# Transposing half of the probability tiles by VectorE and DMA: two attention blocks on eight cores

## The chip, the cores and the metric

The kernel runs on the 8 cores of one Trainium2 chip. Each core holds 4 of the 32 images and never talks to another core. The metric is the device time in microseconds (us) of the slowest core. A core has five engines with a queue each: TensorE (PE; its weight loads are listed apart as PEld), VectorE (DVE), ScalarE (ACT), GpSimd (POOL) and SyncE (SP), which here issues the DMAs. Engines wait for one another by semaphores; each works through its queue in order.

## The reference

Two attention blocks follow one another on x of shape (32, 128, 32, 32): 128 channels, 1024 tokens per image. Biases and scales are left out of this sketch; block 0 normalises 32 groups of channels, block 1 eight.

```python
for block in (0, 1):
    hn   = group_norm(x)                     # per image
    q, k, v = Wq @ hn, Wk @ hn, Wv @ hn      # 128 x 1024 each
    attn = softmax(q.T @ k / sqrt(128))      # 1024 x 1024, over the last axis
    x    = x + Wo @ (v @ attn.T)
```

## The kernel before

**Work.** A core does eight steps (four images in block 0, then the same four in block 1), each in eight slots. In slot t of step a the scores of 128 queries (a tile) against all 1024 keys are made: six matmuls (L571 to L574). Every fp32 product is made from a high and a low part in the type fp32r: high x high, high x low, low x high. The first operand of a matmul, the stationary one, is loaded into the array ahead of it (LDWEIGHTS, 128 columns); the second streams through.

**The way of a tile.** VectorE adds a row term and takes the maximum (`maxima`, L766); ScalarE takes the exponential with the row sum (`exponentials`, L446); VectorE takes the reciprocal (L774); ScalarE or GpSimd scales the tile's rows (`divide`, L453, L365). `ACT_DIVIDES` (L39) maps a slot of ScalarE to the tile that it divides there; GpSimd divides the others. `probs` has two buffers of eight tiles, by the parity of the step.

**Transposes and products.** The product with v contracts over keys, so the probabilities must have keys on partitions. That is done in turns: a turn is one half of the queries (four tiles) and one quarter of the keys (two blocks of 128), eight 128x128 transposes by TensorE (`transposes`, L605: `probs` is the stationary operand, `identity` streams) into the two banks of `ps_trans`. ScalarE copies the high part out (`high_probs`, L437), VectorE subtracts to get the low part (`low_probs`, L783). In the next slot TensorE makes the six matmuls of the turn's products (L508 to L510) into `ps_out`. The turns of the first half of the queries stand in slots 6, 7 and, one step later, 0 and 1; those of the second half in slots 2 to 5 of that later step. So there are 64 turns. `trans_emptied` lets the next transposes and the products go on.

**The front of the next step.** While step a runs, the statistics, the normalised image `hn` (GpSimd L374), its high part (ScalarE L407) and low part (VectorE `low_hn`, L719), and the projections `q0`, `q1` (three matmuls each) and `v0` to `v2` (L537, fp32 with `ext_t` streaming and `hn` stationary, two passes for each of eight tiles) of step a + 1 are made. The tables `BEHIND_SCORES`, `BEHIND_TRANSPOSES` and `AT_END` (L60 to L74) say in which slot, and at which of three places in TensorE's slot, each comes; `start(f)` says at which slot the front of step f begins. VectorE and ScalarE take them in the slot behind (`made_before`).

**Output.** When half of the queries is done (slots 3 and 7), VectorE adds bias and residual (`output`, L793) into `between` (block 0) or `result` (block 1). SP loads all images at the start and stores `result` when it is done.

**Order.** No scheduler: each engine's `step` function writes its queue by hand. In a slot TensorE does scores, transposes, products; VectorE reciprocal, output, low parts of projections, statistics, `maxima`, `low_probs`; ScalarE high parts of projections, `divide`, `high_probs`, `exponentials`.

Of the kernel before, what the change touches and what calls it, by code (L numbers as in the profile page):

```python
# [38 lines left out]
ACT_DIVIDES = {0: 7, 1: 0, 4: 2, 6: 4, 7: 6}  # L39
# [11 lines left out]
def start(f):  # L51

    return 2 if f == 1 else 1
# [7 lines left out]
                 (0, 6): (1, "q0"), (0, 7): (1, "v0"), (1, 0): (1, "q1"), (1, 1): (1, "v1"), (1, 2): (1, "v2")}  # L61
BEHIND_TRANSPOSES = {}
AT_END = {}
for _f in range(1, STEPS):
    def _at(after_start, step=_f - 1):
        return step + (start(step + 1) + after_start) // TILES, (start(step + 1) + after_start) % TILES
    AT_END[_at(0)] = (_f, "mean")
    BEHIND_TRANSPOSES[_at(1)] = (_f, "var")
    if _f > 1:
        AT_END[_at(4)] = (_f, "q0")  # L70
        AT_END[_at(5)] = (_f, "v0")
        AT_END[_at(6)] = (_f, "q1")
        AT_END[_at(7)] = (_f, "v1")
        BEHIND_SCORES[_at(8)] = (_f, "v2")  # L74
# [16 lines left out]
Work = namedtuple("Work", "block source to ready stored")  # L91


def two_blocks(nc, x, weights, vectors, out):
    ctx = ExitStack()
    with ctx:
# [26 lines left out]
        between = [sb(f"between{i}", [P, N]) for i in range(IMAGES)]  # L123
        result = sb("result", [P, N])
# [7 lines left out]
        probs = [sb(f"probs{i}", [P, TILES, N]) for i in (0, 1)]  # L132
# [17 lines left out]
        ps_trans = ctx.enter_context(nc.psum_tensor("ps_trans", [P, N], F32))  # L150
        ps_front = ctx.enter_context(nc.psum_tensor("ps_front", [P, HALF], F32))
# [21 lines left out]

        trans_filled = sem("trans_filled")
# [44 lines left out]
        FIRST_BANK = {"var": 0, "q0": 1, "v0": 0, "v1": 1, "v2": 0}  # L219

        def trans_half(f, name):

            return FIRST_BANK.get(name) if f == 0 else None

        def bank(f, name):

            half = trans_half(f, name)
            return ps_front[:, :] if half is None else ps_trans[:, half * HALF:(half + 1) * HALF]

        def emptied_before(f, name):  # L230

            return max([i + 1 for i in range(use(f, name)) if trans_half(*ORDER[i]) == trans_half(f, name)], default=0)
# [13 lines left out]

        def turn(a, slot):
# [7 lines left out]
        def first(m):  # L255

            second_half = first_image_second_half_loaded if m == 0 else image_loaded[m]
            return Work(0, image[m], between[m], [(image_loaded[m], 16), (second_half, 16)], None)

        def second(m):  # L260

            return Work(1, between[m], result, [(out_done, 2 * m + 1), (out_done, 2 * m + 2)], 16 * m)
# [17 lines left out]
        def trans_banks(slot, now):  # L280

            return [ps_trans, *ps_scores][slot % 3] if now is None else ps_trans

        def made_before(a, slot):

            item = AT_END.get((a, slot - 1) if slot else (a - 1, TILES - 1))
            return item if item and item[1] != "mean" else None
# [23 lines left out]
        def _(sp):  # L311
# [10 lines left out]
            for m in range(IMAGES - 1):  # L322
                sp.wait_ge(out_done, 2 * (IMAGES + m + 1))
                sp.dma_start(results[m], result[:, :]).then_inc(result_stored, 16)
            for half in range(2):
                part = slice(half * HALF, (half + 1) * HALF)
                sp.wait_ge(out_done, 2 * STEPS - 1 + half)
                sp.dma_start(results[IMAGES - 1][:, part], result[:, part]).then_inc(result_stored, 16)
# [5 lines left out]
        def _(pool):  # L334
# [26 lines left out]
            def divide(n, parity, tile):  # L361
# [3 lines left out]
                pool.tensor_scalar(probs[parity][:, tile, :], probs[parity][:, tile, :],  # L365
# [3 lines left out]
            def normalised(f, source):  # L369

                pool.wait_ge(norm_ready, NORM * (f + 1))
                for half in range(2):
# [3 lines left out]

            def front(f, parity, work):
                reciprocal_spread(f)
                normalised(f, work.source)

            def step(a, parity, before, now, after):
                if after and a > 0:
                    reciprocal_spread(a + 1)
                if now:
                    for tile in POOL_DIVIDES:
                        divide(8 * a + tile, parity, tile)
# [480 lines left out]
```

## Time and profile before

| | |
|---|---|
| time, median of 3 runs | 294.27 us (294.12 to 294.83) |
| the profiled execution: time, span on its slowest core | 294.06 us, 292.4 us |
| spans of the eight cores | 290.7 to 292.4 us |
| busy: TensorE, VectorE, ScalarE, GpSimd | 279.1, 229.0, 215.3, 46.1 us |
| DMA | 5.00 MB, most of it in the first two of 40 slices |
| chain that ended last, by engine | TensorE 84%, ScalarE 6%, VectorE 5%, DMA 3% |

The span runs from the first to the last instruction of a core; the time has some 1.7 us more around it. Busy shares are means over the span: the first 40 us (loads, weights, step 0) and the last 20 us look different from the seven steps between. Busy times of matmuls overlap, as they are pipelined: what one costs is read from the chain of waits or from the distance of two starts.

### The profile page before, as it was taken

The page shows a single profiled execution, that of the slowest core. Times are in us where ns is not written, and L with a number is a line of the kernel's source. Part 1 is how long each engine was busy: PE and PEld are TensorE (multiplying, and loading weights), DVE is VectorE, ACT ScalarE, POOL GpSimd, SP SyncE. Part 2 cuts the span into 40 slices and gives each one's busy share as a digit, 9 for nine tenths or more (in the row PEclk, how much of TensorE's full clock was granted, in tenths as well). Part 3 has the DMA queues.
Part 4 walks back from the last instruction along what each step waited for, and adds up shares of the span by engine and source line. Part 5 has one row for each costly group of instructions (what it writes and reads, how often), then busy time and mean ns, then how long its engine had stood idle before and what let it go on. Part 6 is the DMA issues. An engine that isn't in the chain of part 4 may idle for free.

```text
span 292.4 us, 4345 instructions; the slowest of 8 cores (290.7 to 292.4 us)
## 1 busy us (share of the span) xinstructions
PE 279.1 (95%) x1538; PEld 234.7 (80%) x1538; DVE 229.0 (78%) x498; ACT 215.3 (74%) x355; POOL 46.1 (16%) x61
## 2 busy tenths in 40 slices
PE   6699789999999999999999999999999999999995
PEld 6677567788888888888888888888888888888883
DVE  2358848879889887979889787979889787787663
ACT  1227878688876897788876897778876898777841
POOL 3201410231004110231004110131004110111000
PEclk9669999999999999999999999999999999999999
DMA  6500000000000000000000000000100010000100
GB/s 169 190 2 1 0 0 0 3 0 0 2 1 2 0 0 0 2 0 3 1 0 1 2 0 0 2 0 3 72 1 2 0 55 17 2 1 0 74 36 36
DMA packets 1893, 5.00 MB, mean 17 GB/s; under 512 B 336, under 2 KB 336, under 8 KB 1872
## 3 DMA queue, kind: packets, MB, share of 16 engines
q1 hardware_dynamic: 1872, 4.73, 4.9%
q8 instruction: 12, 0.20, 0.3%
q14 instruction: 9, 0.07, 0.1%
HBM read 2.63 MB, written 2.10 MB: 16 GB/s over the span
## 4 chain that ended last, share of the span: by engine, by line
PE 84%; ACT 6%; DVE 5%; DMA 3%; issue 1%; SPq 1%; DVEq 0%
PE ps_trans L605 16%; PE ps_out L508 10%; PE ps_out L510 10%; PE ps_out L509 10%; PE ps_scores L571 9%; PE ps_scores L572 9%; PE ps_scores L574 9%; PE ps_front L537 4%; DMA w_raw<-in_weights 3%; ACT probs L446 2%; DVE ps_scores L766 2%; ACT probs L453 1%; PE ps_scores L605 1%; DVE probs_t_low L783 1%; PE ps_front L510 1%; PE ps_front L509 1%
## 5 line engine op out<-in xcount | busy, mean ns | idle before, releaser
L783 DVE TENSOR_TENSOR probs_t_low<-ps_trans,probs_t_high 128x512 fp32r<-128x512 f32 x120 | 77.0, 684 | 11.4 <-ACT probs_t_high L437 10.4
L766 DVE CUSTOM_DVE_ANT_0 ps_scores<-ps_scores,row_term 128x1024 f32<-128x1024 f32 x64 | 78.4, 1225 | 9.1 <-PE ps_scores L574 8.3
L437 ACT ACTIVATE probs_t_high<-ps_trans 128x512 fp32r<-128x512 f32 x120 | 65.0, 595 | 26.0 <-PE ps_trans L605 23.9
L446 ACT ACTIVATE probs<-ps_scores,neg_max 128x1024 f32<-128x1024 f32 x64 | 71.7, 1120 | 8.6 <-DVE neg_max L766 8.5
L605 PE MATMUL ps_trans<-identity,probs 128*128 128x128 f32 x480 | 62.6, 273 | 2.0 <-DVE probs_t_low L783 2.0
L605 PEld LDWEIGHTS ps_trans<-identity,probs 128*128 128x128 f32 x480 | 55.5, 140 | 9.6 <-DVE probs_t_low L783 2.9
L508 PE MATMUL ps_out<-probs_t_high,v_high 128*128 128x512 f32 x128 | 55.9, 437 | 0.0
L571 PE MATMUL ps_scores<-hn_s_high,g_high 128*128 128x512 f32 x128 | 52.9, 413 | 1.3 <-ACT probs L446 0.9
L572 PE MATMUL ps_scores<-hn_s_low,g_high 128*128 128x512 f32 x128 | 50.5, 394 | 0.0
L510 PE MATMUL ps_out<-probs_t_high,v_low 128*128 128x512 f32 x128 | 50.4, 394 | 0.0
L509 PE MATMUL ps_out<-probs_t_low,v_high 128*128 128x512 f32 x128 | 50.2, 392 | 0.0
L453 ACT ACTIVATE probs<-probs,inv_sum 128x1024 f32<-128x1024 f32 x40 | 45.8, 1146 | 0.8 <-DVE inv_sum L774 0.8
L365 POOL TENSOR_SCALAR probs<-probs,inv_sum 128x1024 f32<-128x1024 f32 x24 | 27.0, 1125 | 100.6 <-DVE inv_sum L774 100.6
L574 PE MATMUL ps_scores<-hn_s_high,g_low 128*128 128x512 f32 x128 | 39.7, 391 | 0.0
L571 PEld LDWEIGHTS ps_scores<-hn_s_high,g_high 128*128 128x128 f32 x128 | 24.3, 190 | 7.0 <-ACT probs L446 2.0
L510 PEld LDWEIGHTS ps_out<-probs_t_high,v_low 128*128 128x128 f32 x128 | 24.0, 188 | 5.7
L574 PEld LDWEIGHTS ps_scores<-hn_s_high,g_low 128*128 128x128 f32 x128 | 24.0, 188 | 5.5
L572 PEld LDWEIGHTS ps_scores<-hn_s_low,g_high 128*128 128x128 f32 x128 | 24.4, 191 | 4.5
L508 PEld LDWEIGHTS ps_out<-probs_t_high,v_high 128*128 128x128 f32 x128 | 24.2, 189 | 3.7 <-DVE probs_t_low L783 0.5
L509 PEld LDWEIGHTS ps_out<-probs_t_low,v_high 128*128 128x128 f32 x128 | 24.3, 190 | 2.9
L359 POOL TENSOR_TENSOR rstd<-var_eps,minus_half 128x1 f32<-128x1 f32 x8 | 4.4, 550 | 116.0 <-DVE var_eps L700 116.0
L417 ACT ACTIVATE v_high<-ps_front 128x384 fp32r<-128x384 f32 (+1 forms) x21 | 9.6, 456 | 13.4 <-PE ps_front L537 12.8
(104 smaller groups left out, 266.6 us busy)
## 6 DMA issues: line engine op xcount, KB each, us to landing
image<-in_x SPq DMA_DIRECT2D x3, 512.0 KB, 8.9
out<-result SPq DMA_DIRECT2D x3, 512.0 KB, 2.7
image<-in_x SPq DMA_DIRECT2D x2, 256.0 KB, 2.9
w_raw<-in_weights SPq DMA_DIRECT2D x2, 256.0 KB, 6.7
out<-result SPq DMA_DIRECT2D x2, 256.0 KB, 2.2
column<-in_vectors SPq DMA_DIRECT2D x1, 6.0 KB, 5.3
```

Source lines behind the costliest of these rows:

```text
L437: act.activation(probs_t[slot % 2][HIGH][:, part], trans_banks(slot, now)[:, part], ACT.Copy) \
L446: act.activation(probs[parity][:, tile, :], ps_scores[tile % 2][:, :], ACT.Exp, scale=-1.0, bias=neg_max[parity][:, tile:tile + 1], accum_ ...
L453: act.activation(probs[parity][:, tile, :], probs[parity][:, tile, :], ACT.Copy, scale=inv_sum[parity][:, tile:tile + 1]).then_inc(act_div ...
L508: pe.matmul(ps, stationary[HIGH], moving[HIGH], start=start, stop=False)
L509: pe.matmul(ps, stationary[HIGH], moving[LOW], start=False, stop=False)
L510: return pe.matmul(ps, stationary[LOW], moving[HIGH], start=False, stop=stop)
L571: pe.matmul(ps, queries[HIGH], hn_split[parity][HIGH][:, keys], start=True, stop=False)
L572: pe.matmul(ps, queries[HIGH], hn_split[parity][LOW][:, keys], start=False, stop=False)
L574: mm = pe.matmul(ps, queries[LOW], hn_split[parity][HIGH][:, keys], start=False, stop=True)
L605: mm = pe.transpose(trans_banks(slot, now)[:, at:at + P], probs[parity][:, 4 * half + j, key:key + P], identity[:, :])
L766: dve.tensor_tensor_reduce(out=ps_scores[tile % 2][:, :], in0=ps_scores[tile % 2][:, :], in1=row_term[parity][:, tile:tile + 1].broadcast_ ...
L783: dve.tensor_tensor(low_part[:, part], trans_banks(slot, now)[:, part], high_part[:, part].bitcast(F32), ALU.subtract).then_inc(trans_empt ...
```

## The change

Of each four tiles of a half, two (`MOVED`) no longer go through TensorE. VectorE transposes them in blocks of 32x32 (`make_blocks`), 28 instructions on 128x1024 in all. SP then moves block (query block, key block) to partition block (key block) with 16 DMAs per half, 64 KB each (`move_blocks`). ScalarE copies the high part from the moved blocks (`high_moved`), GpSimd subtracts to get the low part (`low_moved`). TensorE transposes the other two tiles: four transposes a turn instead of eight, into one bank; ScalarE and VectorE take one instruction of 512 elements for them instead of two. The first half of step 0 and the last half of step 7 (`WHOLLY_BY_PE`) stay with TensorE wholly: eight turns.

Tokens are now dealt out to tiles with a step of four inside a half (`tokens_of`), as queries and as keys, in scores, value projections and transposes. `probs` has one buffer (and two tiles `first_probs` for step 0), `ps_front` gets a second bank. `low_hn` moves to GpSimd. ScalarE divides three tiles a step instead of five, GpSimd five instead of three. The projections of a step move to other slots. The outputs are written over the images, without `between` and `result`.

```diff
-ACT_DIVIDES = {0: 7, 1: 0, 4: 2, 6: 4, 7: 6}
+MOVED = 2
+WHOLLY_BY_PE = ((0, 0), (STEPS - 1, HALVES - 1))
+ACT_DIVIDES = {0: 7, 4: 3, 5: 4}
...
-        probs = [sb(f"probs{i}", [P, TILES, N]) for i in (0, 1)]
+        probs = sb("probs", [P, TILES, N])
+        first_probs = sb("first_probs", [P, MOVED, N])
+        blocks = [sb(f"blocks{h}", [P, BLOCKS, TILES, MOVED * BLOCK]) for h in range(HALVES)]
+        moved = [sb(f"moved{h}", [P, BLOCKS, TILES, MOVED * BLOCK]) for h in range(HALVES)]
...
+        def tokens_of(operand, tile):
+            half, t = divmod(tile, QUARTER)
+            return operand[:, half * HALF:(half + 1) * HALF].rearrange("p (q t) -> p t q", t=QUARTER)[:, t]
+        def trans_bank():
+            return ps_trans[:, 0:2 * BY_PE * P].rearrange("p (i k q t) -> p (i k) q t", k=2, i=BLOCKS, q=BLOCK)
...
+        def by_query(quarter_):
+            return quarter_[:, :].rearrange("p (c q t) -> p c q t", q=BLOCK, t=QUARTER)
+        def by_pe(quarter_):
+            return by_query(quarter_)[:, :, :, MOVED:]
+        def by_dma(quarter_):
+            return by_query(quarter_)[:, :, :, 0:MOVED]
...
+        def first_half(a, slot):
+            return turn(a, slot) < QUARTER
+        def last_half(a, slot):
+            return a == STEPS and slot >= 2
...
+            def move_blocks(a, half):
+                sp.wait_ge(blocks_made, MOVED * (HALVES * a + half))
+                wait(sp, moved_low, moved_count(TILES * (a - 1) + QUARTER * half + QUARTER - 1))
+                for query_block in range(BLOCKS):
+                    for key_block in range(BLOCKS):
+                        sp.dma_start(moved[half][key_block * BLOCK:(key_block + 1) * BLOCK, query_block, :, :],
+                                     blocks[half][query_block * BLOCK:(query_block + 1) * BLOCK, key_block, :, :]) \
+                            .then_inc(blocks_moved[half], 16)
+            for a in range(STEPS):
+                for half in range(HALVES):
+                    if (a, half) not in WHOLLY_BY_PE:
+                        move_blocks(a, half)
+                if a > IMAGES:
+                    sp.wait_ge(out_done, 2 * a)
+                    sp.dma_start(results[a - 1 - IMAGES], image[a - 1 - IMAGES][:, :]).then_inc(result_stored, 16)
...
+            def low_hn(f, halves):
+                for half in halves:
+                    part = slice(half * HALF, (half + 1) * HALF)
+                    pool.wait_ge(hn_ready, 2 * f + half + 1)
+                    pool.wait_ge(hn_high_ready, 2 * f + half + 1)
+                    pool.tensor_tensor(hn_split[f % 2][LOW][:, part], hn[f % 2][:, part],
+                                       hn_split[f % 2][HIGH][:, part].bitcast(F32), ALU.subtract) \
+                        .then_inc(hn_low_ready, 1)
+            def low_moved(a, slot):
+                half, quarter, of_before = transposed(slot)
+                high_part, low_part = probs_t[slot % 2]
+                pool.wait_ge(moved_high, moved_count(turn(a, slot)))
+                pool.tensor_tensor(by_dma(low_part), moved_keys(half, quarter), by_dma(high_part).bitcast(F32),
+                                   ALU.subtract).then_inc(moved_low, 1)
...
             def step(a, parity, before, now, after):
+                for slot in range(TILES):
+                    since = slot - start(a + 1) if after else None
+                    last = (slot - 1) % TILES
+                    if last in POOL_DIVIDES and (now if slot else before):
+                        divide(8 * a + slot - 1, parity if slot else 1 - parity, last)
+                    by_dma_too = not first_half(a, slot) and not last_half(a, slot)
+                    if has_transposes(slot, before, now) and by_dma_too:
+                        low_moved(a, slot)
+                    if since == 1:
+                        reciprocal_spread(a + 1)
+                    if a == 0 and since == 2:
+                        normalised(a + 1, after.source, range(2))
+                    if a == 0 and since == 3:
+                        low_hn(a + 1, range(2))
+                    if a > 0 and since in (3, 4):
+                        low_hn(a + 1, (since - 3,))
+                    if a > 0 and since in (2, 3):
+                        normalised(a + 1, after.source, (since - 2,))
...
+                else:
+                    act.wait_ge(trans_filled, filled(turn(a, slot)))
+                    act.activation(by_pe(high_part), trans_bank(), ACT.Copy).then_inc(trans_high, 1)
+            def high_moved(a, slot):
+                half, quarter, of_before = transposed(slot)
                 wait(act, pv_done, turn(a, slot) - 1)
-                for i in range(2):
-                    part = slice(i * HALF, (i + 1) * HALF)
-                    act.wait_ge(trans_filled, 2 * turn(a, slot) + i + 1)
-                    act.activation(probs_t[slot % 2][HIGH][:, part], trans_banks(slot, now)[:, part], ACT.Copy) \
-                        .then_inc(trans_high, 1)
+                if quarter == 0:
+                    act.wait_ge(blocks_moved[half], moved_by_dma(half, a - 1 if of_before else a))
+                act.activation(by_dma(probs_t[slot % 2][HIGH]), moved_keys(half, quarter), ACT.Copy) \
+                    .then_inc(moved_high, 1)
...
-                        tokens = slice(tile * P, (tile + 1) * P)
-                        mm = pe.matmul(piece(bank(f, name), name)[:, tile - PIECES[name][0], :], hn[f % 2][:, tokens],
+                        mm = pe.matmul(piece(bank(f, name), name)[:, tile - PIECES[name][0], :],
+                                       tokens_of(hn[f % 2], tile),
...
-                queries = part(g[parity], slice(tile * P, (tile + 1) * P))
+                queries = [tokens_of(o, tile) for o in g[parity]]
...
+                else:
+                    pe.wait_ge(trans_emptied, filled(turn(a, slot) - 1))
+                    for k in range(2):
+                        for t in range(MOVED, QUARTER):
+                            to = trans_bank().rearrange("p (i k) q t -> p k t i q", k=2)[:, k, t - MOVED]
+                            mm = pe.transpose(to, tokens_of(probs[:, QUARTER * half + t, :], 2 * quarter + k),
+                                              identity[:, :])
+                    mm.then_inc(trans_filled, 1)
...
+                pe.wait_ge(trans_emptied, filled(turn(a, slot) - 1))
+                wait(pe, moved_low, moved_count(turn(a, slot) - 1))
                 for i in range(2):
-                    pe.wait_ge(trans_emptied, 2 * (turn(a, slot) - 1) + i + 1)
                     key = 2 * quarter + i
                     mm = split_product(ps_out[:, :], part(values, slice(key * P, (key + 1) * P)),
-                                       part(probs_t[done_in % 2], slice(i * HALF, (i + 1) * HALF)),
+                                       [of_keys(o, i) for o in probs_t[done_in % 2]],
                                        start=(key == 0), stop=(key == TILES - 1))
...
+                    if has_transposes(slot, before, now) and first_half(a, slot):
+                        transposes_whole(a, slot, 1)
...
+                else:
+                    dve.wait_ge(trans_high, filled(turn(a, slot)))
+                    dve.tensor_tensor(by_pe(low_part), trans_bank(), by_pe(high_part).bitcast(F32),
+                                      ALU.subtract).then_inc(trans_emptied, 1)
+            def make_blocks(a, tile):
+                half, t = divmod(tile, QUARTER)
+                if t == 0:
+                    wait(dve, blocks_moved[half], moved_by_dma(half, a - 1))
+                by_act, by_pool = scaled(tile + 1, a)
+                if tile in POOL_DIVIDES:
+                    dve.wait_ge(pool_divided, by_pool)
+                else:
+                    dve.wait_ge(act_divided, by_act)
+                to = blocks[half][:, :, :, :].rearrange("p i (h k) (q t) -> p t h i k q", h=HALVES, t=MOVED)[:, t]
+                dve.transpose(to, probs[:, tile, :].rearrange("p (h i k t) -> p h i t k", h=HALVES, i=BLOCKS,
+                                                              t=QUARTER)).then_inc(blocks_made, 1)
...
                 dve.wait_ge(pv_done, 8 * a + 4 * half + 4)
-                if half == 0 and work.block == 1:
-                    wait(dve, result_stored, work.stored)
                 part = slice(half * HALF, (half + 1) * HALF)
-                dve.scalar_tensor_tensor(work.to[:, part], ps_out[:, :], b_out[work.block][:, :],
+                dve.scalar_tensor_tensor(work.source[:, part], ps_out[:, :], b_out[work.block][:, :],
                                          work.source[:, part], ALU.add, ALU.add).then_inc(out_done, 1)
...
+                    if before and slot in (3, 7):
+                        output(slot // 4, a - 1, before)
...
-                    if before and slot in (3, 7):
-                        output(slot // 4, a - 1, before)
```

## Rows read from the trace of the kernel before

**Rows 1.** The page's first block: engine, busy us, share, instructions.
```profile
span 292.4 us, 4345 instructions; the slowest of 8 cores (290.7 to 292.4 us)
PE 279.1 (95%) x1538; PEld 234.7 (80%) x1538; DVE 229.0 (78%) x498; ACT 215.3 (74%) x355; POOL 46.1 (16%) x61
```

**Rows 2.** Busy time by stretch.
```profile
core 3: us, PE busy (x) PEld busy (x) DVE busy (x) ACT busy (x) POOL busy (x), PEclk, DMA share, GB/s
24.00:40.00 16.00, 12.32 (x62) 9.09 (x61) 11.96 (x31) 13.73 (x22) 5.43 (x6) 1.00 0.00 1
...
139.00:172.00 33.00, 32.96 (x188) 27.94 (x187) 28.32 (x62) 26.65 (x45) 5.42 (x6) 1.00 0.00 1
```

**Rows 3.** Chain of waits in order of time, one slot and projections: start, us, what.
```profile
156.59 0.23 PE ps_scores L571
...
157.98 0.87 PE ps_trans L605 x8
158.85 0.24 PE ps_out L508
...
160.23 0.23 PE ps_scores L571
...
167.53 0.23 PE ps_front L508
...
171.88 0.67 PE ps_front L537 x6
```

**Rows 4.** List of waits: total us, times, longest.
```profile
PE ps_trans L605 <- DVE probs_t_low L783: 2.0, 2, 1.4
```

**Rows 5.** Chain of waits in step 0.
```profile
25.24 1.04 ACT probs L453
...
33.52 1.04 ACT probs L453
```

**Rows 6.** Weight loads in order of time: start, us, line, operands.
```profile
149.94 0.91 PEld L605 LDWEIGHTS ps_trans<-identity,probs 128*128 128x128 f32 x8
150.82 0.19 PEld L508 LDWEIGHTS ps_out<-probs_t_high,v_high 128*128 128x128 f32 x1
```

**Rows 7.** Chain of waits, weight setup at the half clock.
```profile
13.47 0.43 PE ps_out L503 x2
```

**Rows 8.** Groups of VectorE: busy us, mean ns | idle before.
```profile
L766 DVE CUSTOM_DVE_ANT_0 ps_scores<-ps_scores,row_term 128x1024 f32<-128x1024 f32 x64 | 78.4, 1225 | 9.1 <-PE ps_scores L574 8.3
L783 DVE TENSOR_TENSOR probs_t_low<-ps_trans,probs_t_high 128x512 fp32r<-128x512 f32 x120 | 77.0, 684 | 11.4 <-ACT probs_t_high L437 10.4 <-DVE var_eps L700 1.0
L719 DVE TENSOR_TENSOR hn_s_low<-hn,hn_s_high 128x512 fp32r<-128x512 f32 x16 | 11.0, 726 | 0.4 <-ACT hn_s_high L407 0.4
L793 DVE SCALAR_TENSOR_TENSOR result<-ps_out,b_out,between 128x512 f32<-128x512 f32 x8 | 5.9, 739 | 1.5 <-PE ps_out L510 1.5
```

**Rows 9.** Groups of ScalarE.
```profile
L437 ACT ACTIVATE probs_t_high<-ps_trans 128x512 fp32r<-128x512 f32 x120 | 65.0, 595 | 26.0 <-PE ps_trans L605 23.9 <-PE ps_out L510 1.2
L453 ACT ACTIVATE probs<-probs,inv_sum 128x1024 f32<-128x1024 f32 x40 | 45.8, 1146 | 0.8 <-DVE inv_sum L774 0.8
L407 ACT ACTIVATE hn_s_high<-between,shift,gain 128x512 fp32r<-128x512 f32 x8 | 6.1, 820 | 0.0
```

**Rows 10.** Groups of GpSimd.
```profile
L365 POOL TENSOR_SCALAR probs<-probs,inv_sum 128x1024 f32<-128x1024 f32 x24 | 27.0, 1125 | 100.6 <-DVE inv_sum L774 100.6
L374 POOL TENSOR_SCALAR hn<-between,gain,shift 128x512 f32<-128x512 f32 x8 | 6.1, 763 | 1.5 <-DVE shift L711 1.5
```

**Rows 11.** SP's queue in order of time: start, us, line.
```profile
2.16 0.43 SPq L316 DMA_DIRECT2D column<-in_vectors  x1
2.63 0.43 SPq L317 DMA_DIRECT2D image<-in_x  x1
3.11 0.43 SPq L318 DMA_DIRECT2D w_raw<-in_weights  x1
```

**Rows 12.** DMA issues: count, KB each, us from issue to landing.
```profile
image<-in_x SPq DMA_DIRECT2D x3, 512.0 KB, 8.9
out<-result SPq DMA_DIRECT2D x3, 512.0 KB, 2.7
...
out<-result SPq DMA_DIRECT2D x2, 256.0 KB, 2.2
```

**Rows 13.** The page's second block: GB/s in 40 slices.
```profile
GB/s 169 190 2 1 0 0 0 3 0 0 2 1 2 0 0 0 2 0 3 1 0 1 2 0 0 2 0 3 72 1 2 0 55 17 2 1 0 74 36 36
```

More of the change, by code:

```diff
@@ L278, in has_products @@
             return (before is not None or slot >= 7) and (now is not None or slot < 7)
-        def trans_banks(slot, now):
-            return [ps_trans, *ps_scores][slot % 3] if now is None else ps_trans
         def made_before(a, slot):
-            item = AT_END.get((a, slot - 1) if slot else (a - 1, TILES - 1))
-            return item if item and item[1] != "mean" else None
+            last = (a, slot - 1) if slot else (a - 1, TILES - 1)
+            made = [at[last] for at in (BEHIND_TRANSPOSES, AT_END) if last in at and at[last][1] not in ("mean", "var")]
+            return made[0] if made else None
         def setup_bank(l):
@@ L381, in step @@
             def step(a, parity, before, now, after):
[L382 to L386, printed above, removed]
-                        if a == 0 and tile == POOL_DIVIDES[0]:
-                            reciprocal_spread(1)
-                        if after and tile == POOL_DIVIDES[0]:
-                            normalised(a + 1, after.source)
+                for slot in range(TILES):
[16 more added lines that the diff above has]
+                        normalised(a + 1, after.source, (since - 2,))
@@ L424, in front @@
                 setup(0)
-                normalised(f, work.source)
+                normalised(f, work.source, range(2))
                 setup(1)
@@ L467, in step @@
                     if a == 0 and slot == start(1) + 2:
-                        normalised(1, after.source)
+                        normalised(1, after.source, range(2))
                     tile = act_divides(slot, a, parity, before, now)
@@ L575, in scores, with transposes @@
                 mm.then_inc(scores_ready, 1)
-            def divided(tiles, a):
-                by_act = len([t for t in range(tiles) if t in ACT_DIVIDES.values()])
-                return len(ACT_DIVIDES) * a + by_act, len(POOL_DIVIDES) * a + tiles - by_act
-            def transposes(a, parity, slot, now):
+            def transposes(a, slot):
                 half, quarter, of_before = transposed(slot)
-                if of_before:
-                    parity = 1 - parity
                 if quarter == 0:
-                    by_act, by_pool = divided(4 * half + 4, a - 1 if of_before else a)
+                    by_act, by_pool = scaled(QUARTER * (half + 1), a - 1 if of_before else a)
                     pe.wait_ge(act_divided, by_act)
@@ L818, in step @@
                         low(name, f)
+                    tile = slot - 2
+                    if a == 0 and tile >= 0 and tile % QUARTER < MOVED and (a, tile // QUARTER) not in WHOLLY_BY_PE:
+                        make_blocks(a, tile)
                     if now and a > 0:
                         maxima(8 * a + slot, a, parity, slot)
+                        if since == 2:
+                            gain_and_shift(a + 1, after.block)
                     if since == 1:
@@ L823, in step @@
                     if has_transposes(slot, before, now):
-                        low_probs(a, slot, now)
-                    for half in range(2):
-                        if since == 3:
-                            low_hn(a + 1, half)
+                        low_probs(a, slot)
+                    tile = slot - 1
+                    if a > 0 and now and tile >= 0 and tile % QUARTER < MOVED and (a, tile // QUARTER) not in WHOLLY_BY_PE:
+                        make_blocks(a, tile)
             pipeline(front, step)
```

161 lines of the change are left out of this document (103 added, 58 removed).

## The prediction

> **What bounds the kernel now.** I read the page's first block, then the busy time by stretch, the chain of waits in order of time, the list of waits, and only then the groups of each engine. The reader is to see one thing in all of them: from 40 us on TensorE does not wait. It is busy 279.1 of 292.4 us [rows 1]; between 139 and 172 us it is busy 32.96 of 33.00 us at granted clock 1.00, VectorE 28.32, ScalarE 26.65 and GpSimd 5.42 [rows 2]. The chain there holds matmuls of TensorE end to end [rows 3]: six of the scores (156.59 to 157.98, 1.39 us), eight transposes (0.87), six of the products (158.85 to 160.23, 1.38), then the next scores. Every row after that repeats the pattern, with the projections put between: three matmuls of 0.23 for a query half, six or four pieces of 0.11 for values. A slot without projections is 3.64 us, and a step is 8 x 3.64 + 2 x 0.69 + 16 x 0.112 + about 0.5 for mean and variance = 32.8 us, so seven full steps are most of the span. All waits of the transposes for VectorE are 2.0 us in the whole execution [rows 4]. So one microsecond off TensorE in steps 1 to 7 is one off the end, until another engine's 28 us of 33 comes too near.
>
> Before 40 us it is different: TensorE is busy 12.32 of 16 us [rows 2], and the chain of step 0 goes through ScalarE, divisions of 1.04 us among it [rows 5].
>
> **TensorE's part of the change.** There are 64 turns (half, quarter) of eight transposes, 512 in all. The first four turns and the last four keep eight. The other 56 keep four, so 224 transposes go. What does one cost? Eight loads start at 149.94 and the next load, that of the products, at 150.82: 0.88 us, 0.110 each [rows 6]; the chain says 0.87, 0.109 each [rows 3]. A transpose streams only 128 columns, while the product's matmul streams 512 in 0.23: it is the weight load that fills the 0.109. Saved: 224 x 0.109 = 24.4 us, all of it between slot 2 of step 1 and slot 1 of step 8, where TensorE is the path. A step falls from 32.8 to 32.8 - 8 x 4 x 0.109 = 29.3 us.
>
> The diff does one more thing to TensorE which its title does not name: the stationary operands of scores, value projections and remaining transposes are now taken with a step of four elements (tokens_of). No row has a strided load. The low end of its price is nothing (0.109 a load, as now; it can't gain, as the same 128 columns are loaded). The high end is the slowest load-bound spacing in the trace, 0.43 us for two loads with one-column matmuls, 0.215 each, from the stretch at the half clock [rows 7]. I take nothing, as the full-clock row is the nearer one: same count, same type, same clock. The other end is a rival below. Scores can hide a load up to 0.23 behind the matmul in front; value pieces (0.112) and transposes can't.
>
> **The other engines, as sums.** VectorE: 56 subtractions fewer at 77.0 / 120 = 0.64 (-35.9); 14 low parts of the normalised image go to GpSimd at 0.69 (-9.6) [rows 8]; 28 block transposes of 128x1024 come. No row has one. The low end is the one pass over 1024 elements that it has, 1.22 [rows 8]; the high end is twice that, 2.45, as both its sides are strided. I take 1.22, from the same engine, size and type: +34.2. In a step: 28.3 - 8 x 0.64 - 2 x 0.69 + 4 x 1.22 = 26.7 us of 29.3, against 28.3 of 33 now. ScalarE: 16 divisions fewer at 1.146 (-18.3); 56 evictions from PSUM at 0.54 become 56 copies from SBUF at 0.76, by the row for 512 elements read from SBUF (+12.3) [rows 9]; in a step 26.65 - 2.3 + 1.8 = 26.1. GpSimd: 16 divisions more at 1.125 (+18); 70 subtractions with two inputs of 512. No row has these; low end 0.76 (one input of 512), high end 1.53 (twice that); I take 1.125, the row that reads 1024 elements [rows 10]: +79. GpSimd comes to 143 us, half the span. Its result is wanted by the products of the next slot: divide (1.1) and subtract (1.1) fit in a slot of 3.66; at 1.53 they still do. That hides GpSimd, and without this cover each slot would lose the excess.
>
> **The new queue.** SP issues 16 transfers of 64 KB per half, 224 in all. Issues start 0.47 us apart (2.16 to 2.63 to 3.11) [rows 11], so the last of 16 starts 7.05 us behind the first. Landing took 2.2 us for 256 KB and 2.7 for 512 KB at the end, so an estimate of 1.9 for 64 KB; the other end is the 8.9 of the images at the start [rows 12]. I take 1.9: nothing else is in flight here either. The last block of a half is made at the end of slot 2 or 6 and wanted by ScalarE's copy in slot 6 or 2: three slots, 11 us, against 9.0. Seen as a loop, one half's landing releases ScalarE's copy and eviction (0.76 + 0.54), VectorE's subtraction and block transpose (0.64 + 1.22), some 0.2 of hops, and then the next half's transfers: 3.4 + 9.0 = 12.4 us per half, against 14.7 that TensorE takes for a half. So it is hidden, with 2.3 us to spare. What stands behind it: ScalarE's in-order queue, so the eviction and the exponential of that slot, then scores two slots on. A late landing stops everything. The stores of results come behind a step's second 16 issues and before the next first 16 (one issue of 0.4): free.
>
> **Smaller edits.** Writing results over the images removes a wait that no row shows: nothing. ps_trans shrinks to one bank: a turn's transposes now wait for the one subtraction of the turn before, some 1.3 us ahead by the order on VectorE: nothing, but that slack is what VectorE's 26.7 of 29.3 can eat. In the first four turns the second four transposes stand behind the products and use the same bank: about 1 us a turn, +4 (0 to 6). ScalarE divides two tiles instead of four in step 0, on the chain there, at 1.04 [rows 5]: -2 (-2 to 0, as GpSimd may be late in its place). The eviction of an output half moves to the head of VectorE's slots 3 and 7, behind the block transpose of the slot before, and the products of that slot wait for it: scores and transposes take 1.39 + 0.44 us from a slot's start, while VectorE, which does maximum, subtraction and block transpose (1.22 + 0.64 + 1.22) from the end of the scores of the slot before, has the eviction (0.74, its two-input price for 512 [rows 8]) done some 0.3 us later than that. Two a step, seven steps: +4 (0 to 8).
>
> **The sum.** The profiled execution took 294.06 us (span 292.4). 294.06 - 24.4 + 4 - 2 + 4 = 275.7. The median shown is 294.27, 0.2 above, within the runs' spread: 276. This case spans 267 to 286. Chance 0.46.
>
> **Rivals.**
> (a) Strided loads cost double. Loads that can't be hidden are 288 transposes and 128 value pieces, 416; at 0.218 each that is 416 x 0.109 = +45.3, so 294.06 - 24.4 + 45.3 = 315 (300 to 322): the remaining four transposes cost what eight did, and the value pieces 14 us more. It decides from 24.4 / 416 = 0.059 us extra per load, 0.168 in all. For it: the transposes are load-bound, so any slowing shows at once. Against: the load's 128 columns in 0.109 are half the pace at which a matmul reads 512 in 0.23, so there may be room. Chance 0.27. The Trainium skill, Advanced Engine Details and Errata, section Memory Cachelines, says that SBUF is read in lines of 16 bytes, that two hits on a line are needed to absorb the latency, and that an access pattern with a new line for each element is slower; a step of four fp32 elements is just that. By that rule this rival, by the unstrided row the forecast; no row before can settle it.
> (b) VectorE becomes the bound, block transposes at 2.45: its step is 28.3 - 6.5 + 9.8 = 31.6 us, and its two late evictions of an output, 0.3 + 1.2 each, put TensorE's at 29.3 + 3.0 = 32.3. At 32.0, seven steps gain 5.6: 288 (281 to 293). For it: the diff strides both sides. Chance 0.10.
> (c) The transfers land late. With landing L the loop is 7.05 + L + 3.4 per half; over 14.7 from L = 4.2, and each microsecond more costs 14. The gain is gone at L = 4.2 + 18 / 14 = 5.5, and at the 8.9 of the start it would be 276 + 14 x 4.7 = 342. For it: 16 issues in a row on one queue, where no more than eight stood before. Against: 64 KB per 0.47 us is 139 GB/s, below the 169 and 190 of the first two slices [rows 13]. A middle value, L = 6, gives 301 (283 to 330). Chance 0.13, of it 0.04 still faster.
> (d) The transposes go and the time stays, because one of VectorE's, ScalarE's and GpSimd's new waits takes each slot back to 3.64 us: 294 (291 to 297). Against: no engine's sum is above 27 us a step. Chance 0.04, of it 0.01 faster and 0.03 the same.
>
> **The numbers.** The measurement tells about 0.3% (0.9 us) from no change. Faster: 0.46 + 0.10 + 0.04 + 0.01 = 0.61. Same: 0.03 + 0.01 from the edges of (c) = 0.04. Slower: 0.27 + 0.08 = 0.35. The range goes from the foot of the forecast, 267, to 316, the middle of (a); above it lie the upper half of (a) and the worst of (c), about 0.17.
>
> **What would show it.** After: 288 transposes, their spacing still 0.109 and the value pieces still 0.112 (0.2 would be (a)); scores and products at 0.23; steps of 29.3 to 30.3; block transposes near 1.2 on VectorE, busy about 217 in all; GpSimd near 143; the list of waits without a large entry from ScalarE's copy of moved blocks to a DMA. The prediction fails if a load's price rises, if that DMA entry is long, or if TensorE's idle time before the scores or products grows beyond 1 us a step. The granted clock should stay at 1.00, the level of 2.4 GHz, as TensorE's gaps stay short.

## The result, and the profile after

The kernel after the change takes 324.36 us (median of 4 runs, 323.67 to 332.67) against 294.19: ratio 1.101, interval 1.098 to 1.105. It is slower by 10%, and above the upper end of the predicted range. One of its four runs, 332.67, had a lower granted clock on one die and is left out of the ratio. The page of the changed kernel, its first block and the shares of the chain of waits by engine:

```profile
span 321.9 us, 4183 instructions; the slowest of 8 cores (320.4 to 321.9 us)
PE 287.6 (89%) x1314; PEld 255.1 (79%) x1314; DVE 246.7 (77%) x456; ACT 204.0 (63%) x339; POOL 154.2 (48%) x147
...
DVE 39%; ACT 24%; issue 13%; PE 12%; SPq 6%; DMA 4%; ACTq 0%; DVEq 0%
```

Against [rows 1], 224 matmuls are gone, yet VectorE's busy time has risen from 229.0 to 246.7, and the chain, 84% TensorE on the page of before, is now 39% VectorE and 24% ScalarE. Where the 29.5 us of span came from is read from VectorE's evictions of an output's first half in its timeline: the first starts at 70.24 (58.71 before), the sixth at 245.91 (223.53).

| part of the span | before | after | difference |
|---|---|---|---|
| up to the first of these evictions | 58.7 | 70.2 | +11.5 |
| five steps, to the sixth | 164.8 (33.0 each) | 175.7 (35.1 each) | +10.9 |
| from there to the end | 68.9 | 76.0 | +7.1 |

Busy time by stretch, from 35 us to the first of these evictions and over one whole step (us; PE, PEld, DVE, ACT, POOL busy; granted clock):

```profile
core 7: us, PE busy (x) PEld busy (x) DVE busy (x) ACT busy (x) POOL busy (x), PEclk, DMA share, GB/s
35.00:70.00 35.00, 26.13 (x119) 22.45 (x117) 24.25 (x42) 17.80 (x31) 7.60 (x8) 0.90 0.12 31
...
140.50:175.65 35.15, 33.08 (x154) 29.80 (x154) 30.83 (x56) 25.44 (x42) 20.57 (x18) 1.00 0.24 61
```

In the step of [rows 2] VectorE was busy 28.3 of 33.0 us. It is now busy 30.8 of 35.15, where the sum had 26.7. The groups of the kernel after say with what (busy us, mean ns | idle before):

```profile
L971 DVE STREAM_TRANSPOSE blocks<-probs 128x1024 f32<-128x1024 f32 x28 | 57.7, 2062 | 0.0
L875 DVE SCALAR_TENSOR_TENSOR shift<-neg_mean,gain,column 128x1 f32<-128x1 f32 x8 | 8.0, 997 | 0.3
L498 POOL TENSOR_TENSOR probs_t_low<-moved,probs_t_high 128x512 fp32r<-128x512 f32 x56 | 74.0, 1322 | 40.0 <-ACT probs_t_high L586 40.0
L724 PEld LDWEIGHTS ps_scores<-hn_s_low,g_high 128*128 128x128 f32 x128 | 40.0, 312 | 0.2
L751 PEld LDWEIGHTS ps_trans<-identity,probs 128*128 128x128 f32 x224 | 34.5, 206 | 11.6 <-DVE probs_t_low L957 10.2 <-issue 0.6
```

The shift in the same view of the kernel before:

```profile
L711 DVE SCALAR_TENSOR_TENSOR shift<-neg_mean,gain,column 128x1 f32<-128x1 f32 x8 | 1.8, 220 | 0.3
```

The 28 block transposes take 2.06 us each, not 1.22. The tiny shift, one column, went from 0.22 to 1.00 us on average. Together they explain the busy time of the step: 26.7 + 4 x 0.84 + 1.0 (1.26 - 0.22 in a middle step) = 31.1. TensorE's own instructions in order of time (start, us):

```profile
148.81 0.63 PE L751 MATMUL ps_trans<-identity,probs 128*128 128x128 f32 x4
149.27 1.55 PE L688 MATMUL ps_front<-ext_t,hn 128*128 128x130 f32 x6
150.58 0.48 PE L660 MATMUL ps_out<-probs_t_high,v_high 128*128 128x512 f32 x1
```

From start to start the four transposes cost 0.46, 0.115 each, about what they did in [rows 6], though their loads with a step of four elements take 206 ns (140 before). The six value pieces cost 1.31, 0.218 each, twice the 0.112 of [rows 3]. So TensorE has 8 x (1.39 + 0.46 + 1.38) + 1.38 + 16 x 0.218 + 0.5 = 31.2 us of work in a step that lasts 35.1: it waits. For whom, two stretches of the chain of waits in the same step show:

```profile
143.16 1.21 ACT probs L595 x2
144.37 0.70 ACT hn_s_high L540
145.07 0.28 ACT v_high L550
145.34 1.04 ACT probs L602
...
150.69 0.52 ACT probs_t_high L578
...
154.54 1.14 DVE ps_scores L930
155.68 0.06 DVE neg_max L930
155.74 0.55 DVE probs_t_low L957
156.29 1.14 DVE blocks L971
157.43 0.72 issue
158.15 0.73 DVE image L979
...
160.76 1.21 ACT probs L595 x2
161.98 0.02 issue
162.00 0.17 DVE inv_sum L938
```

In the first stretch, 143.16 to 151.21, ScalarE's queue sets the pace, and VectorE waits there for 2.75 of the 4.3 us that it stands idle in this step. In the second VectorE's queue is worked off end to end (the "issue" of 0.72 lies inside the block transpose that starts at 156.18 and takes 2.07), and at its end it waits for ScalarE's exponential, which had itself waited for VectorE's maximum. TensorE is in neither stretch. The list of waits (us, times, longest) shows the two halves of that ring, TensorE's wait for the late eviction of an output, and the wait for the transfers that the change added:

```profile
ACT probs L595 <- DVE neg_max L930: 45.4, 39, 2.7
DVE inv_sum L938 <- ACT probs L595: 16.1, 29, 0.7
PE ps_out L660 <- DVE image L979: 7.5, 13, 1.0
ACT probs_t_high L586 <- DMA moved<-blocks: 9.0, 7, 1.9
```

One transfer lands 2.0 us after its issue (median). But the issues start 0.62 us apart, where the forecast had 0.47, as the chain shows towards the end:

```profile
263.66 0.51 SPq L420
264.21 0.58 SPq L420
264.83 0.57 SPq L420
...
273.10 2.06 DMA moved<-blocks
```

The 16 transfers of this half have landed 11.5 us behind the first issue, and no half takes less than 11.2, where the sum had 9.0. In the steps between the two ends ScalarE waits for them once a step, 0.8 to 1.5 us, and the chain doesn't go through them; from 263.7 to 291.7 us it goes through two batches, one after the other. So they are not hidden there.

Last the start. The chain in the first step, where a turn's second four transposes use the same PSUM bank as its first four:

```profile
38.08 1.94 DVE blocks L971
40.03 0.58 DVE probs_t_low L947
...
40.65 1.13 PE ps_trans L765 x4
41.78 0.43 PE ps_scores L723
```

TensorE stands still until VectorE has emptied the bank, with the next slot's scores queued behind it, and when it goes on its matmuls take 0.43 us in place of 0.23: the lower level, 1.2 GHz; the granted clock is 0.90 on average between 35 and 70 us.

### The profile page after: what moved, and what is told of

Read it like the earlier page. It is cut to its first block, busy times and chain, and to the rows that moved or that the text cites. A ratio compares the mean times of both kernels' runs of the same rounds, so it can differ in the third digit from the quotient of the medians.

```text
span 321.9 us, 4183 instructions; the slowest of 8 cores (320.4 to 321.9 us)
## 1 busy us (share of the span) xinstructions
PE 287.6 (89%) x1314; PEld 255.1 (79%) x1314; DVE 246.7 (77%) x456; ACT 204.0 (63%) x339; POOL 154.2 (48%) x147
## 4 chain that ended last, share of the span: by engine, by line
DVE 39%; ACT 24%; issue 13%; PE 12%; SPq 6%; DMA 4%; ACTq 0%; DVEq 0%
DVE ps_scores L930 12%; ACT probs L595 9%; DVE blocks L971 9%; SPq L420 6%; ACT probs L602 5%; DVE probs_t_low L957 3%; DVE image L979 3%; ACT probs_t_high L586 3%; ACT probs_t_high L578 2%; DVE shift L875 2%; DMA w_raw<-in_weights 2%; DVE v_low L900 2%; DVE bn L843 2%; ACT hn_s_high L540 2%; DVE g_low L905 2%
## 5 line engine op out<-in xcount | busy, mean ns | idle before, releaser
L498 POOL TENSOR_TENSOR probs_t_low<-moved,probs_t_high 128x512 fp32r<-128x512 f32 x56 | 74.0, 1322 | 40.0 <-ACT probs_t_high L586 40.0
L471 POOL TENSOR_SCALAR probs<-probs,inv_sum 128x1024 f32<-128x1024 f32 x38 | 42.7, 1124 | 89.3 <-DVE inv_sum L938 89.3
L971 DVE STREAM_TRANSPOSE blocks<-probs 128x1024 f32<-128x1024 f32 x28 | 57.7, 2062 | 0.0
L957 DVE TENSOR_TENSOR probs_t_low<-ps_trans,probs_t_high 128x512 fp32r<-128x512 f32 x56 | 38.6, 690 | 15.5 <-ACT probs_t_high L578 14.3
L586 ACT ACTIVATE probs_t_high<-moved 128x512 fp32r<-128x512 f32 x56 | 37.3, 666 | 13.6 <-DMA moved<-blocks 9.0
L751 PEld LDWEIGHTS ps_trans<-identity,probs 128*128 128x128 f32 x224 | 34.5, 206 | 11.6 <-DVE probs_t_low L957 10.2
L751 PE MATMUL ps_trans<-identity,probs 128*128 128x128 f32 x224 | 37.3, 290 | 6.8 <-DVE probs_t_low L957 6.6
L578 ACT ACTIVATE probs_t_high<-ps_trans 128x512 fp32r<-128x512 f32 x56 | 35.0, 625 | 9.9 <-PE ps_trans L751 9.9
L688 PE MATMUL ps_front<-ext_t,hn 128*128 128x130 f32 x118 | 30.7, 395 | 0.0
L688 PEld LDWEIGHTS ps_front<-ext_t,hn 128*128 128x128 f32 x118 | 29.3, 326 | 0.2
```

The lines of the kernel that those rows point to most:

```text
L498: pool.tensor_tensor(by_dma(low_part), moved_keys(half, quarter), by_dma(high_part).bitcast(F32), ALU.subtract).then_inc(moved_low, 1)
L688: mm = pe.matmul(piece(bank(f, name), name)[:, tile - PIECES[name][0], :], tokens_of(hn[f % 2], tile), ext_t[block][:, :], start=True, sto ...
L751: mm = pe.transpose(to, tokens_of(probs[:, QUARTER * half + t, :], 2 * quarter + k), identity[:, :])
L971: dve.transpose(to, probs[:, tile, :].rearrange("p (h i k t) -> p h i t k", h=HALVES, i=BLOCKS, t=QUARTER)).then_inc(blocks_made, 1)
```

## The experiments

Two theories were set against each other first. S: the strides cost on TensorE and on VectorE, and both add up. L: VectorE's queue sets the step, and what TensorE's strided loads cost is hidden behind it.

**e1: no strides.** Every operand that the change takes with a step (stationary operands and what the block transposes read, four elements; what they write, two; evictions, pairs with a step of four) is laid out in runs, with the transfers, waits and counts as they are.

```diff
-            half, t = divmod(tile, QUARTER)
-            return operand[:, half * HALF:(half + 1) * HALF].rearrange("p (q t) -> p t q", t=QUARTER)[:, t]
+            return operand[:, tile * P:(tile + 1) * P]
...
-                to = blocks[half][:, :, :, :].rearrange("p i (h k) (q t) -> p t h i k q", h=HALVES, t=MOVED)[:, t]
+                to = blocks[half][:, :, :, :].rearrange("p i j (t q) -> p t j i q", t=MOVED)[:, t]
```

> Every step of four is gone: tile t holds 128 tokens in a row, the block transposes read 1024 elements in a row and write runs of 32, all weight loads and PSUM writes are contiguous. Same instructions, same transfers, same result. Theory S (strides): a step falls by 4 x 0.84 us of block transposes and 16 x 0.106 of value loads, 35.1 to 30.0, so about 324 - 7 x 5.1 = 288 us. Theory L (VectorE's queue and ScalarE's exponential close a loop that sets the step): only VectorE's 4 x 0.84 counts, 35.1 to 31.8, about 300 us. If the transfers or GpSimd set the step: no change, 324.

Measured: 299.59 us, ratio 1.018 (1.015 to 1.021), as L had it (S: 288); a step is 31.7 us. The group of the block transposes without strides:

```profile
L970 DVE STREAM_TRANSPOSE blocks<-probs 128x1024 f32<-128x1024 f32 x28 | 34.5, 1234 | 0.0
```

One step, columns as above:

```profile
145.40:177.10 31.70, 30.48 (x155) 24.40 (x154) 27.48 (x56) 24.82 (x43) 20.34 (x18) 1.00 0.27 67
```

The strides cost 24.8 us. But without them the kernel is still slower than before, with eight transposes of a turn halved and TensorE's work down to 8 x (1.39 + 0.44 + 1.38) + 1.38 + 16 x 0.112 + 0.5 = 29.4 us a step. That VectorE, busy 27.5 of 31.7, still sets the pace is tested in e7.

**e2: value pieces alone in runs** (they then take other tokens).

```diff
-                                       tokens_of(hn[f % 2], tile),
+                                       hn[f % 2][:, tile * P:(tile + 1) * P],
```

> Only the value projections load their stationary operand contiguously (they then take other tokens into a tile than the keys have, which changes the result). Value pieces should go from 0.218 back to 0.112 us. Theory S: 16 x 0.106 = 1.7 us off a step, about 324 - 12 = 312. Theory L: TensorE is not what sets the step, 321 to 325.

Measured: 323.78 us, 0.6 less than the changed kernel, with the loads back at 200 ns. 16 x 0.105 = 1.7 us a step came off TensorE and nothing off the time: TensorE's wait for the late evictions grew from 7.5 to 18.5 us instead. S falls.

**e3: block transposes alone in runs** (the blocks then land in other places; all else as after).

```diff
-                dve.transpose(to, probs[:, tile, :].rearrange("p (h i k t) -> p h i t k", h=HALVES, i=BLOCKS,
-                                                              t=QUARTER)).then_inc(blocks_made, 1)
+                dve.transpose(to, probs[:, tile, :]).then_inc(blocks_made, 1)
```

> Only the block transposes are contiguous, in and out (1024 elements in a row on both sides; the blocks land in another order, which changes the result). Block transposes should go from 2.06 to about 1.2 us. Theory L: 4 x 0.84 off a step, about 324 - 7 x 3.4 = 300. Theory S: the same or less, as value pieces at 0.218 stand behind it: TensorE's own work is 31.1 a step, 300 to 304. If GpSimd or the transfers set the step: 324.

Measured: 305.36 us, ratio 1.038 (1.036 to 1.040), a step 32.6; both theories had forecast less, 300 and 300 to 304. One edit on VectorE gives 19.0 of e1's 24.8 us. The other strides are worth the remaining 5.8, but only once VectorE has been relieved: the chain is then 54% TensorE, which stands idle for 0.4 us of a step (2.1 after the change). No run parts those strides; the likely ones are those of the value pieces, which still cost TensorE 1.7 us a step here.

**e4: the two ends.** In the first step the block transpose stands behind the subtraction; in the last one the transposes of slot 1 come behind the products of slot 0, where before those of slots 0 and 1 stood one behind the other and shared one bank.

```diff
-                    ahead = (slot,) if now else (0, 1) if slot == 0 else (slot + 1,)
+                    ahead = (slot,) if now else ((0,), (1, 2))[slot] if slot < 2 else (slot + 1,)
...
-                    tile = slot - 1
+                    tile = slot - (1 if a else 2)
```

> Only the two ends: in step 0 the block transposes come behind the subtraction in VectorE's queue, and at the end the transposes of slot 1 come behind the products of slot 0. Theory E (18 of the 30 us are lost in step 0 and at the end, by order): 1.9 us twice at the start, some 3 at the end and the stretches at the half clock, 314 to 319. Rival: the work only moves, 323 to 325.

Measured: 322.33 us, ratio 1.098 (1.094 to 1.103), less gain than the 314 to 319 expected. The stretch behind the sixth eviction went from 76.0 to 71.8, so its half of the edit works; the first eviction came at 71.44, 1.2 later. The block transpose ahead of the subtraction was not what made the start long.

**e5: the shift.** On e1, with two per-partition scalars in place of tensor operands.

```diff
-                dve.scalar_tensor_tensor(shift[:, :], neg_mean[:, :], gain[:, :], vector(block, "beta"),
-                                         ALU.mult, ALU.add).then_inc(norm_ready, 1)
+                dve.tensor_scalar(shift[:, :], neg_mean[:, :], gain[:, :], vector(block, "beta"),
+                                  ALU.mult, ALU.add).then_inc(norm_ready, 1)
```

> All strides taken out as in e1_contig (299.6 us, step 31.7, shift 0.98 us against 0.22 in the kernel before), and the shift computed with one tensor from SBUF and two per-partition scalars in place of three SBUF columns as tensors. Theory W: VectorE's instructions with two tensors in SBUF wait while a GpSimd instruction is in progress, and in this kernel GpSimd is busy 20 of 32 us in a step. Then shift falls to about 0.2, VectorE's queue is 0.8 shorter in each of 7 steps, and the median is about 294. Rival: the 0.98 is not due to GpSimd (it stays as it is, 299.6), or VectorE's queue has slack there (shift falls, time 298 to 300).

Measured: 294.64 us, 5.0 below e1; shift 273 ns on average (980 in e1). That GpSimd makes it wait is seen in e6, which has the old form and both cases. Two stretches of its timeline, GpSimd's and VectorE's instructions (start, us):

```profile
181.62 1.12 POOL L471 TENSOR_SCALAR probs<-probs,inv_sum 128x1024 f32<-128x1024 f32 x1 [0.40 <-DVE inv_sum L937]
182.79 0.22 DVE L874 SCALAR_TENSOR_TENSOR shift<-neg_mean,gain,column 128x1 f32<-128x1 f32 x1
...
214.48 1.30 POOL L498 TENSOR_TENSOR probs_t_low<-moved,probs_t_high 128x512 fp32r<-128x512 f32 x1
214.57 1.23 DVE L874 SCALAR_TENSOR_TENSOR shift<-neg_mean,gain,column 128x1 f32<-128x1 f32 x1
```

With GpSimd just done it takes 0.22; begun 0.09 behind GpSimd's subtraction, it ends with it (215.80 and 215.78). All eight traces with the old form agree: each shift that meets a GpSimd subtraction lasts to its end (1.23 to 1.34 us), each other takes 0.22; the new form takes 0.27 beside the same subtraction. The Trainium skill, SBUF — State Buffer, section Who interferes with whom, says that a VectorE instruction with two inputs in SBUF contends with a GpSimd instruction that reads SBUF, and that whoever comes second blocks until the first is done; the trace agrees, at 1.23 against 0.22 us.

**e6: two banks at the start.** On e1: the second four transposes of the first four turns get one of the two banks of the projections and follow the first four at once.

```diff
-            to = ps_trans[:, :] if first_half(a, slot) else ps_scores[slot % 2][:, k * HALF:(k + 1) * HALF]
+            to = [ps_trans, ps_front[1]][k][:, :] if first_half(a, slot) else ps_scores[slot % 2][:, k * HALF:(k + 1) * HALF]
...
-                    wait(pe, trans_emptied, filled(turn(a, slot), k) - 1)
+                    wait(pe, trans_emptied, filled(turn(a, slot), k) - 2)
```

> As e1_contig, and in the first four turns the second half of each turn's transposes has a PSUM bank of its own (one of the two of the projections, which then use one bank until these turns are over), and is transposed right behind the first half. Theory B: the start is long because TensorE must wait for VectorE to empty the one bank (4.1 and 0.9 us in the trace of e1_contig), with the next scores queued behind. Then the seventh and eighth slots of the first step, 9.7 and 8.4 us, come down to about 6 each (5.3 and 6.0 in the kernel before), VectorE's first output eviction from 66.3 to 60 to 62, and the median to 294 to 296. Rival: VectorE's and ScalarE's queues set these slots (block transposes, divisions): the first eviction stays at 65 to 66 and the median at 298 to 300.

Measured: 291.64 us, ratio 0.992 (0.990 to 0.994), the first version below the kernel before, by 0.8%. The first eviction starts at 57.95 (66.28 in e1), and the steps are no shorter than in e1 (31.9 for 31.7): the 8.0 us are from the start, more than expected (294 to 296). The granted clock between 35 and 70 us is 1.00 (0.90 in e1).

**e7: VectorE relieved.** On e1: from the third half that is moved on, a block transpose covers 32 of 1024 columns; what is moved is then old data.

```diff
+                if (a, half) in ((0, 1), (1, 0)):
                     dve.transpose(to, of).then_inc(blocks_made, 1)
+                else:
+                    dve.transpose(to[:, 0, 0], of[:, 0, 0]).then_inc(blocks_made, 1)
```

> As e1_contig, but from the third quarter of the work on each block transpose covers one 32x32 block column in place of 1024 columns, so VectorE's part of it nearly vanishes while all transfers, evictions and TensorE's work stay (what is moved is then stale data). Theory L: VectorE's in-order queue sets the step (27.5 busy of 31.7 us, the rest its waits for exponentials that wait for it). Then without 4 x 1.2 us in it the step falls to what TensorE has to do, 29.5 to 30.0, and the median to 288 to 290. Rival R: the step is set by latencies of the round trip over the transfers or GpSimd's subtraction, not by the length of VectorE's queue: step 31 to 31.7, median 296 to 300.

Measured: 287.11 us, ratio 0.976 (0.974 to 0.977); five steps of 29.7 us on average. Its chain of waits, one slot:

```profile
143.54 0.44 PE ps_trans L750 x4
143.98 0.23 PE ps_out L659
...
145.14 0.23 PE ps_out L661
145.37 0.12 PE ps_front L673 x2
145.49 0.34 PE ps_scores L722
```

That is the chain of [rows 3] with half the transposes. TensorE is busy 176.6 of the 178.0 us of six steps: it sets the pace again. Transfers, ScalarE's copies and GpSimd's subtractions were all still there, and the time is below R's 296 to 300, so R falls. One doubt is left in this run: shorter block transposes also let each half's transfers start 1 us earlier, and its chain is 18% SP's issues. The changed kernel against e1 speaks for VectorE: there all four block transposes of a step count, 4 x 0.83 = 3.3 us of the 3.4 that a step fell, although only the last of each half stands ahead of transfers.

**e8: what helps, together.** e1 with the edits of e5 and e6 and the last-step half of e4.

> As e1_contig with the shift of e5, the two banks of e6, and in the last step the transposes of e4 (one turn ahead, not two at once). If the three gains add up: 299.6 - 5.4 - 4.5 - 4.2 = about 285.5, below the kernel before (294.2). If they are the same waits seen in several places, or the steps are held by something else, 290 to 296.

Measured: 285.22 us, ratio 0.971 (0.968 to 0.973), beating both kernels. First eviction at 58.38, five steps of 31.2 on average, 68.6 us behind the sixth (72.4 in e1). The expected 285.5 was met in part by luck: with the 5.0 and 8.0 that e5 and e6 gave, the three gains would add up to 282.4, so they overlap by some 3 us. The chain of this version says what stands next:

```profile
DVE 34%; ACT 26%; SPq 17%; issue 7%; PE 7%; DMA 7%; ACTq 0%; DVEq 0%
```

SP's issues and the DMAs, 10% after the change, are now 24%. The steps of 31.4 and 32.3 us are the two whose transfers land latest (12.4 and 13.3 us behind the first issue); three others take 30.7.

## Why the prediction was wrong, point by point

- **224 transposes at 0.109, off TensorE: held, where TensorE is the path.** e7's 29.7 us a step stands against the 29.3 forecast. That the weight load fills the 0.109 was wrong: it rose from 140 to 206 ns and the spacing only to 0.115.
- **Strided loads at nothing: wrong for the value pieces alone** (0.218), and e2 shows that this didn't decide. Rival (a) expected double spacing for all unhidden loads, 315; its time was nearer than the forecast, and its place, TensorE, was wrong.
- **Block transposes at 1.22: the mis-sized term.** 2.06 us, inside the 1.22 to 2.45 that was written down; 28 x 0.84 = 23.5 us on VectorE, of which e3 gave 19.0 in time. Without strides the choice would have been right (1.23). The Trainium skill, Advanced Engine Details and Errata, section Memory Cachelines, names a penalty where each element comes from another 16-byte line. The reading side of the block transposes is such a pattern, and 2.06 for 1.23 us agrees, though no run parts it from the writing side. The prediction weighed that penalty for TensorE's loads alone.
- **"No engine's sum is above 27 us a step", hence TensorE stays the bound: the step that failed.** In e1 VectorE is busy 27.5 us a step (the forecast 26.7 and the shift), below TensorE's 29.4, and still it sets a step of 31.7. VectorE and ScalarE wait for each other, and in one stretch of each step it is ScalarE's queue that is full: VectorE stands idle 4.2 to 4.3 us of a step whether it is busy 30.8 (after the change), 27.5 (e1) or 26.5 (e5). Three of e5's five steps, with VectorE busy as forecast, take 30.7 us. So even at the forecast's prices a step would have gained 2.3 us, not 3.5. In the step of [rows 2] VectorE idled 4.7 us, but there TensorE set the pace, so that row alone couldn't say how much of it would stay. Rival (b) had VectorE as the bound, with a size of 32 us a step; it measured 35.1.
- **The sums had no term for one engine's effect on another's durations.** GpSimd's subtraction at 1.32 (1.125 forecast, inside its bounds) stayed hidden, as said. But GpSimd is now busy 20.6 us of a step (5.4 before), and the shift waits for it: 5.0 us, measured without strides (e5).
- **Single bank in the first four turns: +4 forecast.** The mechanism was named, the size was off: e6 gives 8.0 us, beyond the 0 to 6 written down, as the wait for VectorE holds the next scores too and the clock is lower for a time. The ends (+11.5 and +7.1 in the span) also hold VectorE's dearer block transposes and, in the last step, the one bank of two turns (4.2 in e4).
- **The new queue: landing right (2.0 for 1.9), issues wrong.** At 0.62 us apart for 0.47 a half takes 11.2 us or more in place of 9.0. The forecast's loop, 3.4 + 11.2 = 14.6 us, then has nothing left of its 2.3 us to spare against TensorE's 14.7. Rival (c) blamed the landing and doesn't explain this result, as the steps after the change follow VectorE and ScalarE; but the last transfers are on the chain, and in e8 those of other steps too.
- **Right as written:** TensorE's clock at 1.00 in the step shown; late output evictions inside their bounds (7.5 us of waits, 4 forecast), though by luck, as TensorE would have waited for VectorE anyway: in e2 the same wait is 18.5.

## What to carry to other kernels

Work moved off the bound to an engine that is busy 28 of 33 us is not free because its new sum is smaller. Where two engines wait for each other in every pass, follow one pass through both queues; here that left 4.2 us of a step that no sum of busy times held. When a change alters access patterns, price them on every engine that uses them, and where a range is a factor of two on the second busiest engine, plan with its upper end. A layout in runs, a second bank where a pipeline starts, one turn at a time at its end, and no small two-tensor instructions beside a busy GpSimd turned the same idea from 10% slower to 3% faster.

## What the runs showed of the hardware

A block transpose of 128x1024 fp32 takes 1.23 us in runs and 2.06 where it reads with a step of four elements and writes with a step of two. TensorE's load of 128 columns goes from 190 to 312 ns with a step of four (scores, hidden), the pieces of 130 columns from 0.112 to 0.218 us apart, and transposes of 128 columns only from 0.109 to 0.115. Transfers of 64 KB between partitions start 0.62 us apart on one queue and land 2.0 us behind their issue. A VectorE instruction on one column lasted as long as the GpSimd instruction beside it: 1.23 for 0.22 us.
